# Two-layer cross-attention block: the first layer's output projection made transposed, and its RMS sums of squares moved to TensorE

**Trace summary.** How to read it: one execution, slowest core, us unless ns; L and a number is a source line. 1 busy time by engine, 2 the same in 40 slices (tenths; PEclk the granted TensorE clock), 3 DMA queues, 4 the chain that set the end, 5 groups by cost and what they waited for, 6 DMA issues and landing times.

```text
span 1493.6 us, 26005 instructions
## 1 busy us (share of the span) xinstructions
PE 1416.5 (95%) x8048; PEld 569.7 (38%) x8048; DVE 1024.1 (69%) x1961; ACT 656.0 (44%) x1301; POOL 302.7 (20%) x303
## 2 busy tenths in 40 slices
PE   5789899999999999999999999999999999998988
PEld 4332334343343434343343434343443434342333
DVE  6735477786868676786868676776868676775644
ACT  4433443536354543536354543526354544525322
POOL 5002121222221121222222121212222121210201
PEclk9998899999999999999999999999999999999999
DMA  9760405041150505041240505041240505031000
GB/s 304 162 182 1 127 12 149 19 116 55 58 127 17 155 11 154 12 125 45 74 112 16 155 11 155 11 128 42 88 101 14 154 11 155 11 70 40 8 32 29
DMA packets 95106, 121.22 MB, mean 81 GB/s; under 512 B 18528, under 2 KB 55904, under 8 KB 95072
## 3 DMA queue, kind: packets, MB, share of 16 engines
q1 hardware_dynamic: 93200, 119.07, 28.4%
q10 hardware_dynamic: 1872, 1.72, 0.4%
HBM read 66.67 MB, written 22.22 MB: 60 GB/s over the span
## 4 chain that ended last, share of the span: by engine, by line
PE 74%; DVE 12%; issue 6%; ACT 5%; DMA 1%; SPq 1%; ACTq 0%; DVEq 0%; POOL 0%
PE pair L1447 42%; PE pair L1545 5%; PE pair L1601 4%; PE pair L1585 3%; PE pair L1589 3%; PE pair L1571 3%; PE pair L1641 2%; DVE XH L1152 2%; PE pair L1676 2%; PE pair L1680 2%; DVE mx L1050 2%; ACT Pr L759 1%; PE pair L1660 1%; PE pair L1460 1%; PE pair L1620 1%
## 5 line engine op out<-in xcount | busy, mean ns | idle before, releaser
L1447 PE MATMUL pair<-XH,W 128*128 128x512 f16 x1536 | 360.1, 379 | 2.2 <-DVE XH L1152 1.6
L1050 DVE TENSOR_REDUCE mx<-pair 128x2 f32<-128x308 f32 x512 | 227.2, 470 | 109.9 <-PE pair L1545 109.2
L1447 PEld LDWEIGHTS pair<-XH,W 128*128 128x128 f16 x1536 | 148.6, 98 | 161.5 <-DVE XH L1158 3.7
L1447 PE MATMUL pair<-AT,WQ 128*128 128x512 f16 x768 | 192.8, 379 | 1.0 <-DVE WQ L985 0.7
L1447 PE MATMUL pair<-WO,AO 128*128 128x512 f16 x768 | 187.2, 381 | 3.5 <-POOL AO L648 3.4
L751 ACT ACTIVATE Pr<-pair 128x512 f32<-128x512 f32 x256 | 143.6, 604 | 69.8 <-PE pair L1571 68.0
L648 POOL TENSOR_TENSOR AO<-ybuf,AO 128x512 f16<-128x512 f32 x64 | 87.0, 1370 | 336.1 <-ACT AO L765 336.1
L1115 DVE TENSOR_REDUCE mx<-pair 128x2 f32<-128x308 f32 x256 | 116.0, 476 | 51.7 <-PE pair L1641 50.8
L1545 PE MATMUL pair<-img,Qs 128*128 128x308 f16 x512 | 126.8, 298 | 8.0 <-DVE mx L1050 5.8
L652 POOL TENSOR_TENSOR ry<-msy,mhalf 128x1 f32<-128x1 f32 x64 | 42.4, 672 | 417.3 <-DVE msy L1091 417.3
L798 ACT ACTIVATE Pr<-pair 128x512 f32<-128x512 f32 x160 | 88.6, 595 | 74.6 <-PE pair L1665 66.5
(11 more groups left out here) (173 smaller groups left out, 1973.3 us busy)
## 6 DMA issues: line engine op xcount, KB each, us to landing
Qst<-Qs SPq DMA_DIRECT2D x192, 128.0 KB, 10.0
xin<-x SPq DMA_DIRECT2D x16, 1024.0 KB, 8.0
xt_in<-xt SPq DMA_DIRECT2D x16, 1024.0 KB, 10.5
xres<-x SPq DMA_DIRECT2D x16, 1024.0 KB, 5.3
out<-outb SPq DMA_DIRECT2D x64, 256.0 KB, 2.0
Q1st<-Q1s SPq DMA_DIRECT2D x192, 32.0 KB, 1.8
img<-stacks_d SPq DMA_DIRECT2D x12, 154.0 KB, 9.9
values_d<-Pr ACTq DMA_DIRECT2D x1, 1344.0 KB, 5.4
```

Source lines behind the costliest of these rows:

```text
L1050: dve.tensor_reduce(mx[:, s, 4 * m + 2 * half:4 * m + 2 * half + 2], ring_f[bank_f(f"m{n}")][:, 0:UNIT].rearrange("p (h k) -> p h k", h=2) ...
L1447: ins = pe.matmul(dst, lhs(p, c), rhs(q, c), start=c == 0 and n == 0, stop=c == chunks - 1 and n == len(PASSES) - 1)
```

**Old kernel.**

- time, median of 3: 1494.88
- lowest, highest: 1493.21, 1495.93
- profiled execution: its own time: 1495.35
- profiled execution: its span: 1493.6
- PE (TensorE matmul) busy: 1416.5 (95%)
- PEld (TensorE weight load) busy: 569.7 (38%)
- DVE (VectorE) busy: 1024.1 (69%)
- ACT (ScalarE) busy: 656.0 (44%)
- POOL (GpSimd) busy: 302.7 (20%)
- mean granted TensorE clock: 0.987

**Computes.**

```python
# B=4, S=2048, D=512, 154 context rows; NT=16 tiles of T=512 rows
def layer0(x, ctx):                       # 16 heads of 32
    q = rmsnorm(x, g_q) @ Wq;  k = rmsnorm(ctx, g_c) @ Wk;  v = rmsnorm(ctx, g_c) @ Wv
    o = softmax(q k^T * 32**-0.5, masked) @ v            # per head
    return rmsnorm(x + o @ Wo, g_out)     # rmsnorm(z, g) = z * rsqrt(mean(z*z, -1) + 1e-6) * g
def layer1(x2, ctx):                      # 8 heads of 16, takes what layer0 returned
    X = x2 + softmax((x2 @ W_q) (ctx @ W_k)^T / 4) @ (ctx @ W_v) @ W_o
    return relu(X @ w1.T + b1) @ w2.T + b2 + X
```

**Modification.** The output projection of layer 0 takes the weights as the stationary operand and the attention output as the moving one, so that `y` comes out transposed, with features on partitions; the count and shape of its matmuls stay. The residual is loaded from the transposed copy of `x`. The 16 transposes of `x2` per tile and the two ScalarE evacuations behind each four of them are gone. ScalarE squares `y` into the residual's buffer, without an accumulator; sixteen full-precision matmuls, each with a 128x128 block of squares as the stationary operand and one column of ones as the moving one, sum the squares over partitions and chunks. One VectorE and one GpSimd instruction per tile (before: four each) make the factors, and four transposes spread them over the partitions. VectorE then writes `x2` (f32) straight into its place, ScalarE makes its high part and VectorE its low part. The first product of layer 1 waits for each chunk rather than for all four. The fixed order of the units was also made anew on all engines; of it, the start of a step on TensorE is shown.

```diff
-            def x2_transpose(b_, s):
-                bank = free_b(b_, f"x2t{s}")
+            def square_sums(b_):
+                bank = free_b(b_, "ss")
                 if static_last(b_):
-                    keep_busy(bank, 4)
-                pe.wait_ge(dve_b, DVE_B.upto(b_, f"x2_{s}"))
-                for c in range(C):
-                    ins = pe.transpose(bank[:, c * P:(c + 1) * P], ybuf[:, s, c * P:(c + 1) * P], ident[:, :])
+                    keep_busy(bank, 12)
+                for s in range(SUB):
+                    for c in range(C):
+                        if s == 0:
+                            pe.wait_ge(act_a, ACT_A.upto(b_, f"sqy{c}"))
+                        ins = pe.matmul(bank[:, s:s + 1], xres[:, c, s * P:(s + 1) * P], one[:, 0:1], start=c == 0, stop=c == C - 1)
+                ins.then_inc(pe_b, 1)
+
+            def y_spread(b_):
+                bank = free_b(b_, "rb")
+                if static_last(b_):
+                    keep_busy(bank, 6)
+                pe.wait_ge(pool_b, POOL_B.upto(b_, "ry"))
+                for s in range(SUB):
+                    ins = pe.transpose(bank[:, s * P:(s + 1) * P], ry[:, s:s + 1].to_broadcast([P, P]), ident[:, :])
                 ins.then_inc(pe_b, 1)
...
-            def project_out(a, s, k):
+            def project_out(a, m, k):
...
-                ins = split_chunk(bank[:, :], lambda p, c: AO[:, p, c, s * P:(s + 1) * P],
-                             lambda q, c: WO[:, q, c, :], k, C)
+                ins = split_chunk(bank[:, :], lambda p, c: WO[:, p, c, m * P:(m + 1) * P], lambda q, c: AO[:, q, c, :], k, C)
...
             def query1(b_, k):
...
-                if k == 0:
-                    pe.wait_ge(dve_b, DVE_B.upto(b_, "x2l3"))
+                pe.wait_ge(dve_b, DVE_B.upto(b_, f"x2l{k}"))
...
-            def y_sq(a, s):
-                act.wait_ge(dve_a, DVE_A.upto(a, f"y{s}"))
-                act.activation(AO[:, 0, :, s * P:(s + 1) * P], ybuf[:, s, :].rearrange("p (c n) -> p c n", c=C), ACT.Square,
-                               accum_out=ssy[:, s:s + 1]).then_inc(act_a, 1)
+            def y_sq(a, m):
+                act.wait_ge(dve_a, DVE_A.upto(a, f"y{m}"))
+                act.activation(xres[:, m, :], ybuf[:, m, :], ACT.Square).then_inc(act_a, 1)
 
-            def x2_evac(b_, s):
-                if s == 0 and not static_first(b_):
+            def x2_hi(b_, m):
+                if m == 0 and not static_first(b_):
                     act.wait_ge(dve_b, DVE_B.upto(b_ - 1, "f3"))
-                act.wait_ge(pe_b, PE_B.upto(b_, f"x2t{s}"))
-                src = ring_b[bank_b(f"x2t{s}")][:, :].rearrange("p (c q) -> p c q", c=C)
-                act.activation(XT[:, :, s * P:(s + 1) * P], src, ACT.Copy).then_inc(act_b, 1)
-                act.activation(XS[:, 0, :, s * P:(s + 1) * P], src, ACT.Copy).then_inc(act_b, 1)
+                act.wait_ge(dve_b, DVE_B.upto(b_, f"x2_{m}"))
+                act.activation(XS[:, 0, m, :], XT[:, m, :], ACT.Copy).then_inc(act_b, 1)
...
-            def mean_y(b_, s):
-                dve.wait_ge(act_a, ACT_A.upto(b_, f"sqy{s}"))
-                dve.tensor_scalar(msy[:, s:s + 1], ssy[:, s:s + 1], 1.0 / D, EPS, ALU.mult, ALU.add).then_inc(dve_b, 1)
-
-            def norm_y(b_, s):
-                dve.wait_ge(pool_b, POOL_B.upto(b_, f"ry{s}"))
-                dve.scalar_tensor_tensor(ybuf[:, s, :], ybuf[:, s, :], ry[:, s:s + 1], gout_b[:, :], ALU.mult,
+            def mean_y(b_):
+                dve.wait_ge(pe_b, PE_B.upto(b_, "ss"))
+                dve.tensor_scalar(msy[:, :], ring_b[bank_b("ss")][:, 0:SUB], 1.0 / D, EPS, ALU.mult, ALU.add).then_inc(dve_b, 1)
+
+            def x2_norm(b_, m):
+                if m == 0:
+                    dve.wait_ge(pe_b, PE_B.upto(b_, "rb"))
+                dve.scalar_tensor_tensor(XT[:, m, :], ybuf[:, m, :], gout_c[:, m:m + 1], ring_b[bank_b("rb")][:, :], ALU.mult,
                                          ALU.mult).then_inc(dve_b, 1)
 
-            def x2_lo(b_, s):
-                dve.wait_ge(act_b, ACT_B.upto(b_, f"x2h{s}"))
-                q = slice(s * P, (s + 1) * P)
-                dve.tensor_tensor(XS[:, 1, :, q], ring_b[bank_b(f"x2t{s}")][:, :].rearrange("p (c q) -> p c q", c=C),
-                                  XS[:, 0, :, q], ALU.subtract).then_inc(dve_b, 1)
+            def x2_lo(b_, m):
+                dve.wait_ge(act_b, ACT_B.upto(b_, f"x2h{m}"))
+                dve.tensor_tensor(XS[:, 1, m, :], XT[:, m, :], XS[:, 0, m, :], ALU.subtract).then_inc(dve_b, 1)
...
-            def norm_y(b_, s):
-                pool.wait_ge(dve_b, DVE_B.upto(b_, f"ms{s}"))
-                pool.tensor_tensor(ry[:, s:s + 1], msy[:, s:s + 1], mhalf[:, 0:1], ALU.pow).then_inc(pool_b, 1)
+            def norm_y(b_):
+                pool.wait_ge(dve_b, DVE_B.upto(b_, "ms"))
+                pool.tensor_tensor(ry[:, :], msy[:, :], mhalf[:, :], ALU.pow).then_inc(pool_b, 1)
...
-            def keep_x(f):
-
-                if not static_first(f):
-                    read = value(DVE_A.upto(f - 1, "y3"))
-                    sp.wait_ge(dve_a, read)
-                sp.dma_start(xres[:, :, :], x[bass.ds(f * T, T), :].rearrange("(s p) d -> p s d", p=P)).then_inc(xres_in, 16)
+            def load_residual(a):
+                sp.dma_start(xres[:, :, :], xt[bass.ds(a * D, D), :].rearrange("(c p) n -> p c n", p=P)).then_inc(xres_in, 16)
+
+            def next_residual(a):
+
+                if static_first(a):
+                    return
+                summed = value(PE_B.upto(a - 1, "ss"))
+                sp.wait_ge(pe_b, summed)
+                load_residual(a)
...
             def step(f, a, b_):
                 if a is not None:
-                    for n in range(4):
+                    for n in range(2):
+                        scores_rest(a, n)
+                if b_ is not None:
+                    square_sums(b_)
+                if a is not None:
+                    for n in range(2, 4):
                         scores_rest(a, n)
                     for n in range(2):
                         scores(a, 0, n)
-                if b_ is not None:
-                    x2_transpose(b_, 0)
+                if f is not None:
+                    x_spread(f)
                 if a is not None:
                     for n in range(2, 4):
                         scores(a, 0, n)
-                if f is not None:
-                    x_spread(f)
-                if a is not None:
-                    scores(a, 1, 0)
-                if b_ is not None:
-                    x2_transpose(b_, 1)
-                if a is not None:
-                    scores(a, 1, 1)
+                if b_ is not None:
+                    y_spread(b_)
+                if a is not None:
+                    for n in range(2):
+                        scores(a, 1, n)
                     values(a, 0)
-                    scores(a, 1, 2)
-                if b_ is not None:
-                    x2_transpose(b_, 2)
-                if a is not None:
-                    scores(a, 1, 3)
-                if b_ is not None:
-                    x2_transpose(b_, 3)
-                if a is not None:
+                    for n in range(2, 4):
+                        scores(a, 1, n)
                     denominators(a, 0)
+                if b_ is not None:
+                    for n in range(4):
+                        query1(b_, n)
...
```

More of the change, by code:

```diff
@@ L528, in step @@
                 if b_ is not None:
-                    for n in range(3):
+                    stack1(b_, 0)
+                if f is not None:
+                    load_x(f)
+                if a is not None:
+                    next_residual(a)
+                if b_ is not None:
+                    for n in range(1, 3):
                         stack1(b_, n)
-                    stack_max1(b_)
-                    next_image1(b_)
                 if f is not None:
-                    keep_x(f)
-                    load_x(f)
                     load_xt(f)
@@ L665, in step @@
                 if b_ is not None:
-                    for n in range(2, 4):
-                        norm_y(b_, n)
+                    norm_y(b_)
                 if f is not None:
@@ L825, in step @@
                         exps(a, 0, n)
+                    exps(a, 1, 0)
                 if b_ is not None:
+                    x2_hi(b_, 0)
+                if a is not None:
+                    exps(a, 1, 1)
+                if b_ is not None:
+                    x2_hi(b_, 1)
+                if f is not None:
                     for n in range(2):
-                        x2_evac(b_, n)
+                        x_hi(f, n)
                 if a is not None:
-                    for n in range(3):
+                    for n in range(2, 4):
                         exps(a, 1, n)
@@ L879, in step @@
                 if a is not None:
-                    o_hi(a, 3)
-                if b_ is not None:
```

(238 more changed lines are left out.)

198 lines of the change are left out of this document (67 added, 131 removed).

**Outcome.** New time over old: 1.0427, so slower.

The changed kernel took 1558.33 us (median of 4, 1551.94 to 1560.9), beside 1494.05 for the kernel before in the same comparison: a ratio of 1.0427, 95% interval 1.0405 to 1.0449, so 64 us slower. The profiled execution has a span of 1559.2 us and a mean granted clock of 0.954 (before: 0.987).

A forecast was written before the change was run, and what follows sets the result against it. The prediction took TensorE to set the time: 1495 us, plus about 17 us of added PE work, less 9 us of filled gaps and other savings, gave about 1503 us, with 1483 to 1526 as the range.

The forecast's parts named there:

- Where the kernel is bound: Steady part: TensorE sets the time, busy 392.38 of 400 us; savings on ScalarE, VectorE, GpSimd count only where PE waits.
- What is removed and what comes back: TensorE, per tile: 16 transposes go at 0.111 us each, 28 us for the run; four return for the factors, 7 us.
- The price of a product: Sixteen one-column products per tile: 512 load and matmul pairs, some 0.06 us, at most 0.111; 31 to 57 us, taken 38.
- The clock, which the prediction left out: Steady part on TensorE: read at full clock, with no term in the sum for a change of clock.
- The gap that the products were to fill: Step start on TensorE, idle 0.48 then 0.22 us for exponentials: products fill at least the first, 7 us over the steps.
- 2 us more for other units: Maxima spread between other units and four fewer ScalarE evacuations per tile in the same stage: perhaps 2 us gained.
- The last tile: End of the kernel: four short chains traded for one longer sum, time about equal.
- The strongest way to the other side: Loads at 0.06 us or less, new order closing most of PE's 1.9% idle: about 1485 us; chance of faster 0.34.

**Why the prediction was wrong.**

The forecast of slower was right and its size was not: it said 1503 us, at most 1526, and the kernel took 1558. Two terms of its sum failed: it took all work at full clock, where the clock fell in every steady step, and it took a pair of weight load and matmul at about 0.075 us, where it took 0.114.

The main cause of the measured outcome is the set of sixteen full-precision one-column products per tile, in two ways. They hold TensorE for 3.66 us of each step, and behind them the granted clock falls to 1.2 GHz for 3.4 to 6.9 us, which costs another 1.84 us a step. With three quarters of the products left out (and so a wrong norm) the changed kernel took 1490.5 us, beside 1493.4 for the kernel before; with all of them kept but 128 columns moved in place of one it took 1521.5.

- *Where the kernel is bound.* The prediction took TensorE to set the time, so that work taken from ScalarE, VectorE and GpSimd would give little. The runs bear this out: VectorE's busy share fell from 69% to 66% and ScalarE's from 44% to 40%, yet with a quarter of the products, where TensorE has 0.4 us less to do per step than before, the changed kernel is only level with the one before.

- *What is removed and what comes back.* The prediction took sixteen transposes off at 0.111 us each, 1.8 us a step, and put four back for the factors, 0.44 us. These sizes agree with the steps: with the 3.77 us that the products take where each moves 128 columns, 83.68 - 1.8 + 0.44 + 3.77 = 86.1, and the kernel with 128-column products has steps of 85.93 us.

- *The price of a product.* The prediction read rightly that each full-precision product is two pairs of load and matmul, and that the weight loads pace them, but it put a pair at 0.06 to 0.111 us and took about 0.075. This estimate failed: the difference between the durations of an 8-column load (86 ns) and a 128-column load (142 ns) was taken for the distance between loads. The group of the 128-column loads in the kernel before already had the distance, in its busy time: 28.3 us over 256 loads is 0.111 us. A pair took 0.114 us, just above the bound; in a run of them the weight loads read busy 1.00. That moving one column or 128 makes 3.66 or 3.77 us of it shows that the columns are not what is paid for. 16 x 3.66 = 59 us stands where 38 stood, 21 us more. The Trainium skill, "TensorE: Matmul & The Clock Gate", section "LDWEIGHTS (loading the stationary operand)", gives a weight load as its columns divided by 1.2, in ns, which for 128 is 107; the trace, at 114, agrees to some 7%.

- *The clock, which the prediction left out.* It took all added and removed time at full clock and gave no reason. This is the larger of the two failed terms, 37 us by the kernel with 128-column products. In the changed kernel the clock stands at 0.97 over 300 to 700 us, where it was 1.00. The drop follows the one-column products in every run that has them (with a quarter of them in about every second step), and no run without them shows it in the steady part: with the same weight loads and the same wait of 0.49 us behind them, but 128 columns moved, it stays at 1.00 and the kernel is 37 us faster; put into the kernel before, one-column products took it to 1575.6 us and 128-column ones to 1547.1. The same page of the Trainium skill, section "What's actually happening", describes a clock gate that is set by how busy TensorE has been recently, with one state at 1.2 and one at 2.4 GHz. The trace shows the same two levels, but here the clock fell behind 3.66 us in which the profile has TensorE busy throughout. The clock was low for about 3.4 to 6.9 us of a step, but a step lost only 1.84: part of that stretch TensorE may spend waiting for ScalarE's exponentials anyway. That reading is an argument from the timeline and was not tested by a run of its own. The step lengths fit it in part: from products to products a step with a low stretch of 3.4 us took 87.1 us and one with 6.8 us took 87.9 (two steps in a row), so the second 3.4 us cost 0.8.

- *The gap that the products were to fill.* The prediction gave back at least 0.48 us a step, since TensorE idled for the exponentials there, 7 us in all, and 2 us more for other units. The gap of 0.48 is filled, but the next one grew from 0.22 to 0.49 us, because the units there need exponentials of blocks that TensorE itself only makes after the products: ScalarE waited 3.12 us for them. Of 0.70 us of waits before, 0.49 are left, and at full clock the step is only 0.17 us under the sum of sizes above (86.1 against 85.93), 3 us in 16 steps where 9 had been given back. In the kernel before, with 128-column products added, 3.77 us of records lengthened the step by 3.2, so up to 0.6 us can be covered there, of several waits.

- *The last tile.* It was said to stay about equal. From the end of the feed-forward products of the tile before to the end of layer 1's first product it takes 15.57 us, 12.34 before: the sum needs all four chunks, and its 3.46 us stand in a serial chain behind 2.59 us of filler matmuls, where four short chains had overlapped. That is 3.2 us more. With 128-column products the same stretch takes 14.6 us, so about one of the 3.2 goes with the clock.

- *The strongest way to the other side* was named as loads at 0.06 us or less and a new order that closes most of TensorE's idle time. Neither came. The loads ran at 0.114 us, and TensorE's idle share in the steady part went from 1.9% to 1.4%, at a lower clock; the new order brings no gain that stands out: with only a quarter of the products (0.98 us a step), the steps of full clock took 83.1 to 83.3 us, where the transposes and products alone would make 83.3, and the ratio to the kernel before is 0.999, interval 0.9976 to 1.0004.

By steps: 4.1 us more in each of 13 (2.25 of it at full clock, 1.84 from the clock) are 53 us of the 66 us between the spans. What runs ahead of them is 5 us shorter. The end behind them, in which the last tiles are finished, is 18 us longer, of which 8 us are gone (243.2 to 235.2 us) where the products have 128 columns. The 5 us at the front and the rest of the end were not traced to single causes, other than the 3.2 us of the last tile.

What stays open is how closely the products must stand together for the clock to fall. With a quarter of them it still fell in about every second step. The same sixteen were not tried spread among wide matmuls.

**What to carry to other kernels.**

Where a sum over partitions is made by products with one moving column, count the weight loads: here, with the squares stationary, each full-precision 128x128 block cost two pairs of load and matmul at 0.114 us, as much as two transposes of the same size (0.111 us each), so sixteen such products in place of sixteen transposes doubled the TensorE time there. Look at the granted clock around any stretch in which TensorE reads busy but moves few columns, and count its cost apart from that of the instructions, which an otherwise equal run with more columns does. A unit placed ahead of a wait fills it only if what is waited for is already under way.

**What the runs showed of the hardware that had not been expected.**

- The clock fell from 2.4 to 1.2 GHz behind 3.66 us of one-column f32 products, during which TensorE's matmul and weight load both read busy 1.00, in every steady step; with 128 columns moved by the same products it stayed at 2.4 GHz throughout 300 to 1300 us. With 0.98 us of one-column products it still fell in about every second step, and in the kernel without them in none.
- A full-precision product with a 128x128 stationary block took 0.23 us (two records) with 1 and 0.24 us with 128 moving columns: the other 127 columns were nearly free (3.66 against 3.77 us for sixteen).
